# Weighted delta rule with a routed feed-forward: spreading U over the heads by DMA instead of by TensorE

## The chip, the cores and the metric

The kernel runs on one NeuronCore of a Trainium2 chip. The metric is the device time of one execution in microseconds (us), lower is better. A time that is quoted alone is the median of several runs.

## What is computed

One block with pre-normalization on x of 16 sequences x 512 tokens x 128 features: an attention-like layer (16 heads of 8 features) with a residual, then a mixture of 8 experts (2 per token) plus a shared expert, with a residual. The part that the change touches is the recurrence of the first layer, for each head, in chunks:

```python
def step(carry, xs):                       # W_t, W_avg: one 8x8 state per head
    KiT = jnp.swapaxes(Ki, -1, -2)
    T = jnp.tril(Bi @ KiT, k=-1)
    inv = jnp.linalg.inv(eyeC + T)
    Ui = inv @ (Vi - Bi @ W_t)             # new values
    W_new = W_t + KiT @ Ui
    W_avg_new = coef1 * W_avg + coef2 * W_t + KiT @ (Ui * w_i)
    O_i = Qi @ W_avg * a + Qi @ W_t * c + T_mat * (Qi @ KiT) @ Ui
...
x = x + attn(layernorm(x))                 # projections, convolution, norms, the recurrence, Wout
x = x + ffn(layernorm(x))                  # top-2 of 8 experts and a shared expert
```

## The kernel before, in words

The work is cut into 16 **steps**. A step holds 4 sequences and 128 tokens of each; its tokens are 4 **chunks** of 32 (j = 0 to 3), and a chunk is solved in two halves of 16. A step passes through the projections and the convolution (`prep`, `conv`), products of keys (`cross`, the gram matmuls), a triangular solve of 15 columns on VectorE (`solve`), the recurrence chunk by chunk, the output projection, and the feed-forward layer (45 pieces `ffn`, each into one of three PSUM banks).

Four steps overlap. No scheduler runs: `PLACES` (line 95) lists for each kind of work item the places of its copies on one common time line of 167 places a step, and `order()` (line 130) folds them modulo 167; the quotient says how many steps back the item's step lies (`lag`). Every engine walks this one list (`steps`, line 144) and issues its own part of each item in that order, so an engine that waits holds up all that stands behind it in the list. Waits are written out by hand as counts of semaphores.

The recurrence of a chunk, by items: `keys` turns K on TensorE; `stage` (GpSimd, line 1089) spreads K and Q over four heads or groups by two masks into KX and QX; `S` makes all scores in the bank ps_b, and VectorE scales them into ST; `u0`, `u1` (`new_values`, line 453) make the new values U of each half in ps_a: a matmul of X with minus the identity, then four products with the state Wm; ScalarE copies them to Uh; `w0`, `w1` add to the states in ps_w, and VectorE copies them out by head into Wm. `usum` (GpSimd, line 1100) adds the halves into UF and writes UZ, the weighted U. `rep` (`replicate`, TensorE line 487, VectorE line 915) lays U out for the scores: four matmuls of 128x128 with the constant repsel put a copy of UF for each of the four sequences into ps_b, and VectorE multiplies these by diagmask into UX, so that a row keeps only its heads. `O` (`outputs`, line 494) adds up in ps_b the state terms (Q with Wm, QZ with Zm) and, in 16 small matmuls, ST times UX. `Z` updates the averaged state from UZ. SyncE only loads x and stores the result (line 361), in a loop of its own.

```python
pe.wait_ge(u_summed, done(n.at(2 * NJ, 2 * j)))                  # replicate, TensorE
for b in range(GB):
    mm = pe.matmul(ps_b[:, b * P:(b + 1) * P], repsel[:, b, :], UF[:, :], start=True, stop=True)
...
dve.tensor_tensor(UX[:, :, :], ps_b[:, :].rearrange("p (b d) -> p b d", b=GB), over(diagmask, 1, GB),
                  ALU.mult).then_inc(ux_sb, 1)                   # replicate, VectorE
```

Of the kernel before, what the change touches and what calls it, by code (L numbers as in the profile page):

```python
# [8 lines left out]
ALU = mybir.AluOpType  # L9
# [3 lines left out]
P = 128  # L13
# [27 lines left out]
CONSTS = dict(ident=P, minus_ident=P, blockones=P, headsum=CT, headspread=P, repsel=GB * P, batchmask=GB, headmask=P,  # L41
              groupmask=P, diagmask=P, halfmask=HALVES,
# [9 lines left out]
def emptied(n, q):  # L52

    return done(n.at(per(PREP, "act"), turn(PREP, q)))

# [33 lines left out]
def per(items, who):  # L89
# [18 lines left out]
        prep=(17, 22, 27, 30, 38, 53, 69, 74, 85, 90, 98, 100, 104, 109, 113, 115),
        xn2=(352,),
        S=(186, 216, 250, 303),  # L110
        u1=(187, 221, 260, 302),
        Z=(217, 238, 268, 355),
        keys=(138, 190, 234, 269),
        usum=(191, 202, 251, 297),
        w1=(192, 240, 262, 330),
        rep=(195, 229, 266, 309),
        stage=(137, 196, 207, 285),
        conv=(32, 39, 41, 47),
        O=(200, 244, 281, 313),
        mix=(56,),  # L120
        cross=(57, 59, 65, 66, 68, 70, 76, 80, 87, 88, 96, 97, 103, 107, 116),
        inverse=(58,),
        route=(426,),
        osquare=(314,),
        osum=(317,),
        onorm=(323,),
        oT=(332,),
# [16 lines left out]
def steps(eng, body):  # L144
# [30 lines left out]
def delta_rule_moe_block(nc, x, consts, split, weights, out):  # L175
    with ExitStack() as ctx:
# [18 lines left out]
        def cut(whole, parts, name):  # L195
# [3 lines left out]
        ident, minus_ident, blockones, headsum, headspread, repsel, batchmask, headmask, groupmask, diagmask, halfmask = (  # L199
            cut(c_all, CONSTS, n) for n in list(CONSTS)[:11])  # L200
        repsel = repsel.rearrange("p (b t) -> p b t", b=GB)
# [46 lines left out]
        UF = sb("UF", P)  # L248
        UZ = sb("UZ", P)
        UX = sb("UX", GB, P)  # L250
# [4 lines left out]
        osq = UX.rearrange("p b d -> p (b d)")  # L255
# [30 lines left out]
        y_out = [sem(f"y_out{u}") for u in range(2)]  # L286
        split_in, w_high_in, weights_split = sem("split_in"), sem("w_high_in"), sem("weights_split")
# [3 lines left out]
        def count(name, engine):  # L291
# [6 lines left out]
        s_sb, w_sb, ux_sb, z_sb, o_summed, o_normed, x1_ready = (  # L298
            count(n, "dve") for n in ("s_sb", "w_sb", "ux_sb", "z_sb", "o_summed", "o_normed", "x1_ready"))
# [11 lines left out]
        prep_ps, k_ps, u_ps, s_ps, w_ps, rep_ps, o_ps, z_ps, oT_ps, xo_ps, ffn_ps = (  # L311
            count(n, "pe") for n in ("prep_ps", "k_ps", "u_ps", "s_ps", "w_ps", "rep_ps", "o_ps", "z_ps",
# [904 lines left out]
```

## Time and profile before

| | |
|---|---|
| median of 3 runs | 1477.15 us (1473.56 to 1478.34) |
| the profiled execution: its time, its span | 1472.02 us, 1470.2 us |
| TensorE (PE) busy | 1311.3 us, 89% |
| VectorE (DVE) busy | 1149.2 us, 78% |
| GpSimd (POOL) busy | 860.9 us, 59% |
| ScalarE (ACT) busy | 768.1 us, 52% |
| DMA packets, bytes | 5409, 16.28 MB |

PE, DVE, ACT, POOL are the compute engines; PEld is TensorE's loading of weights, beside its matmuls; SP is SyncE and SPq its queue, from which the transfers are issued. Busy times count an instruction from its start to its end. Matmuls overlap, so what one costs TensorE is the distance from its start to the start of the next. An fp32 matmul appears as two instructions, a transpose as one. In the table by stretches the columns are: the stretch, its length, busy us and instructions of PE, PEld, DVE, ACT and POOL, the clock granted to TensorE (1 is full), the DMA engines' share, and GB/s. In a timeline row stand start, duration, engine, line, operation, output<-inputs, count, and idle time before it with what ended it.

### The profile page before, as it was taken

The numbers are of one execution on the slowest core, as the hardware profiler recorded it, in microseconds if no ns is written. First come the engines' busy times: TensorE is split into PE (matmuls) and PEld (weight loads), VectorE is DVE, ScalarE is ACT, GpSimd is POOL, SyncE is SP. The second block draws the span as 40 slices with busy tenths as digits, with TensorE's granted clock in tenths as the row PEclk, the third lists the DMA queues.
The fourth block names the chain that finished last, engine by engine and source line by source line (L and its number), as shares of the span: only waits on it lengthen the run. The fifth ranks groups of instructions, "written<-read, shape, count | busy, mean of one in ns | idle before, by whom it ended". The sixth has DMA issues, their size and how long they took to land.

```text
span 1470.2 us, 44281 instructions
## 1 busy us (share of the span) xinstructions
PE 1311.3 (89%) x16560; PEld 993.9 (68%) x16560; DVE 1149.2 (78%) x2202; ACT 768.1 (52%) x1829; POOL 860.9 (59%) x1332
## 2 busy tenths in 40 slices
PE   2537699999999999999999999999999999999987
PEld 1123568677776868677686867777686777768776
DVE  4475879798897979798797979888797988977542
ACT  3223355656465555656465565645555565645354
POOL 0417366574756757474676657475674747567233
PEclk9998699999999999999999999999999999999999
DMA  3000000000000000000000000000000000000000
GB/s 155 0 8 2 1 2 2 16 2 17 2 17 2 17 2 2 16 3 19 2 16 2 2 16 2 17 2 19 2 16 2 2 17 2 10 2 9 2 8 8
DMA packets 5409, 16.28 MB, mean 11 GB/s; under 512 B 576, under 2 KB 576, under 8 KB 4800
## 3 DMA queue, kind: packets, MB, share of 16 engines
q1 hardware_dynamic: 5184, 13.28, 2.5%
q8 instruction: 141, 2.31, 0.7%
q14 instruction: 84, 0.69, 0.2%
HBM read 9.09 MB, written 4.19 MB: 9 GB/s over the span
## 4 chain that ended last, share of the span: by engine, by line
PE 39%; DVE 31%; issue 19%; ACT 6%; POOL 3%; DVEq 1%; ACTq 0%; POOLq 0%
DVE X L890 9%; DVE tmp L888 8%; PE ps_prep L432 6%; PE ps_f L393 6%; PE ps_f L395 4%; PE ps_f L394 4%; DVE cv L853 3%; PE ps_b L491 2%; PE ps_f L563 2%; PE ps_prep L427 2%; PE ps_f L564 2%; DVE xn L820 2%; DVE x2n L820 2%; DVE hid L997 2%; PE ps_w L476 1%
## 5 line engine op out<-in xcount | busy, mean ns | idle before, releaser
L997 DVE TENSOR_TENSOR hid<-silu,ps_f 128x512 f32<-128x512 f32 x240 | 164.2, 685 | 123.8 <-PE ps_f L395 96.8
L1105 POOL TENSOR_TENSOR UF<-Uh 128x128 f32<-128x128 f32 x64 | 36.8, 575 | 379.0 <-ACT Uh L682 379.0
L393 PE MATMUL ps_f<-x2T_high,w_low 128*128 128x512 f32 (+1 forms) x496 | 239.4, 483 | 16.6 <-DVE hid L997 13.4
L735 ACT ACTIVATE silu<-ps_f 128x512 f32<-128x512 f32 x240 | 141.3, 594 | 201.0 <-PE ps_f L395 141.8
L729 ACT ACTIVATE wsum<-ps_f,mixw 128x128 f32<-128x128 f32 x576 | 163.1, 369 | 126.7 <-PE ps_f L564 126.6
L890 DVE TENSOR_TENSOR X<-X,tmp 128x960 f32<-128x960 f32 (+14 forms) x240 | 203.1, 846 | 9.3 <-issue 4.7
L888 DVE TENSOR_TENSOR tmp<-G,X 128x960 f32<-128x960 f32 (+14 forms) x240 | 191.3, 797 | 21.3 <-POOL G L1086 13.2
L563 PE MATMUL ps_f<-w_all,hid 128*128 128x128 f32 x1024 | 200.3, 277 | 1.5 <-DVE hid L997 0.9
L564 PE MATMUL ps_f<-w_all,hid 128*128 128x128 f32 x1024 | 198.8, 276 | 0.0
L394 PE MATMUL ps_f<-x2T_low,w_high 128*128 128x512 f32 (+1 forms) x496 | 197.1, 397 | 0.0
L395 PE MATMUL ps_f<-x2T_high,w_high 128*128 128x512 f32 (+1 forms) x496 | 196.7, 397 | 0.0
L1096 POOL TENSOR_TENSOR KX<-K,c_all 128x128 f32<-128x128 f32 x256 | 167.3, 653 | 0.0
L563 PEld LDWEIGHTS ps_f<-w_all,hid 128*128 128x128 f32 x1024 | 156.3, 193 | 4.3 <-ACT wsum L729 1.6
L564 PEld LDWEIGHTS ps_f<-w_all,hid 128*128 128x128 f32 x1024 | 156.3, 193 | 0.0
L432 PE MATMUL ps_prep<-G,c_all 128*128 128x480 f32 x256 | 140.6, 632 | 15.8 <-POOL G L1086 8.8
L1086 POOL TENSOR_TENSOR G<-X,K 128x480 f32<-128x480 f32 (+14 forms) x240 | 152.5, 673 | 1.5
L1097 POOL TENSOR_TENSOR QX<-Q,c_all 128x128 f32<-128x128 f32 x256 | 153.2, 598 | 0.0
L393 PEld LDWEIGHTS ps_f<-x2T_high,w_low 128*128 128x128 f32 (+1 forms) x496 | 91.8, 185 | 72.4 <-DVE hid L997 28.3
L1114 POOL TENSOR_TENSOR wsum<-wsum 128x512 f32<-128x512 f32 x64 | 86.1, 1346 | 90.0 <-ACT wsum L729 90.0
L646 ACT COPY G<-ps_prep 128x480 f32<-128x480 f32 x128 | 71.7, 560 | 118.2 <-PE ps_prep L432 112.9
L394 PEld LDWEIGHTS ps_f<-x2T_low,w_high 128*128 128x128 f32 (+1 forms) x496 | 92.5, 186 | 23.8 <-issue 12.3
L395 PEld LDWEIGHTS ps_f<-x2T_high,w_high 128*128 128x128 f32 (+1 forms) x496 | 92.1, 186 | 23.9 <-issue 0.3
(130 smaller groups left out, 2572.3 us busy)
## 6 DMA issues: line engine op xcount, KB each, us to landing
xin<-in_x SPq DMA_DIRECT2D x16, 256.0 KB, 2.7
out_y<-x SPq DMA_DIRECT2D x16, 256.0 KB, 2.1
hid<-in_split SPq DMA_DIRECT2D x1, 1925.0 KB, 12.6
w_all<-in_weights SPq DMA_DIRECT2D x1, 1352.5 KB, 8.4
c_all<-in_consts SPq DMA_DIRECT2D x1, 1243.0 KB, 5.4
hid<-in_split SPq DMA_DIRECT2D x1, 256.0 KB, 5.6
```

Source lines behind the costliest of these rows:

```text
L393: pe.matmul(o, lhs[1], rhs[0], start=True, stop=False)
L394: pe.matmul(o, lhs[0], rhs[1], start=False, stop=False)
L395: return pe.matmul(o, lhs[0], rhs[0], start=False, stop=True)
L432: mm = pe.matmul(ps_prep[:, 0:GCOLS], blockones, G[:, r * GCOLS:(r + 1) * GCOLS], start=True, stop=True)
L563: pe.matmul(o, hid[:, e, cols], wdown[:, e, :], start=e % 4 == 0, stop=False, skip_group_check=True)
L564: mm = pe.matmul(o, hid[:, E + e // 2, cols], wdown[:, E + e, :], start=False, stop=e % 4 == 3, skip_group_check=True)
L729: ins = act.activation(wsum[:, j % 2, e, :], bank[:, (e % 4) * D:(e % 4 + 1) * D], ACT.Copy, scale=mixw[:, j, e:e + 1])
L888: solve_chain.step(dve.tensor_tensor(tmp[:, :, :, 0:m], over(Ts, 1, 2), over(Xu[:, :, :, s], 3, m), ALU.mult))
L890: ins = dve.tensor_tensor(Xu[:, :, :, s + 1:], Xu[:, :, :, s + 1:], tmp[:, :, :, 0:m], ALU.add)
L997: dve.tensor_tensor(hid[:, k, :], silu[:, k % 2, :], bank[:, :], ALU.mult).then_inc(ffn_dve, 1)
L1096: pool.tensor_tensor(KX[:, s, b], over(Kj[:, b], 1, 4), headmask.rearrange("p (h t) -> p h t", t=CT), ALU.mult)
L1097: pool.tensor_tensor(QX[:, s, b], over(Qj[:, b], 1, 4), groupmask.rearrange("p (h t) -> p h t", t=CT), ALU.mult)
```

## The change

U is no longer laid out by matmuls. SyncE issues, for each chunk, 16 transfers of 32 rows of 128 bytes from UF straight into the blocks of UX that are not zero; UX is zeroed once, and UX and UF have two buffers each. So that the blocks lie on whole groups of 32 partitions and 32 columns, the two masks of `stage` change places, and the 16 small matmuls of `O` write and read their 32 columns as four runs of 8 elements. The matmul with minus the identity becomes a transpose; U then has the other sign, and the weights of the output projection get a factor -1. VectorE's copy of the first half's state no longer waits for `O` of the chunk before. `osq` lies in ST instead of UX. SyncE walks the common list too: `load` and `store` are items with places. `PLACES` has 169 places a step and new numbers throughout.

```diff
-CONSTS = dict(ident=P, minus_ident=P, blockones=P, headsum=CT, headspread=P, repsel=GB * P, batchmask=GB, headmask=P,
-              groupmask=P, diagmask=P, halfmask=HALVES,
+CONSTS = dict(ident=P, blockones=P, headsum=CT, headspread=P, batchmask=GB, headmask=P,
+              groupmask=P, halfmask=HALVES,
...
-        usum=(191, 202, 251, 297),
-        rep=(195, 229, 266, 309),
-        O=(200, 244, 281, 313),
+        usum=(240, 241, 278, 332),
+        rep=(245, 279, 323, 357),
+        O=(256, 290, 326, 358),
+        load=(7,),
+        store=(592,),
...
-        UF = sb("UF", P)
+        UF = sb("UF", 2, P)
-        UX = sb("UX", GB, P)
+        UX = sb("UX", 2, GB, P)
...
+            def spread(n, j):
+                sp.wait_ge(u_summed, done(n.at(2 * NJ, 2 * j)))
+                plain(sp)
+                sp.wait_ge(o_ps, done(n.at(NJ, j - 2)))
+                plain(sp)
+                for a in range(4):
+                    cols = slice(CT * a, CT * (a + 1))
+                    for b in range(GB):
+                        sp.dma_start(UX[CT * a:CT * (a + 1), j % 2, b, cols],
+                                     UF[CT * b:CT * (b + 1), j % 2, cols]).then_inc(ux_in[j % 2], 16)
...
-                mm = pe.matmul(ps_a[:, 0:P], X[:, v, 0, j, :], minus_ident, start=True, stop=fresh,
-                               skip_group_check=True)
+                mm = pe.transpose(ps_a[:, 0:P], X[:, v, 0, j, :], ident)
...
-            def replicate(n, j):
-                pe.wait_ge(u_summed, done(n.at(2 * NJ, 2 * j)))
+            def outputs(n, s, v, j):
                 pe.wait_ge(s_sb, done(n.at(NJ, j)))
-                for b in range(GB):
-                    mm = pe.matmul(ps_b[:, b * P:(b + 1) * P], repsel[:, b, :], UF[:, :], start=True, stop=True)
-                mm.then_inc(rep_ps, 1)
-
-            def outputs(n, s, v, j):
-                pe.wait_ge(ux_sb, done(n.at(NJ, j)))
+                pe.wait_ge(ux_in[j % 2], spread_u(n, j))
                 pe.wait_ge(z_sb, done(n.at(NJ, j - 1)))
...
                 for g in range(4):
+                    heads = lambda ap: ap.rearrange("p (a g c) -> p g a c", a=4, g=4)[:, g]
                     for b, r in enumerate(rows):
-                        mm = pe.matmul(ps_b[r, 32 * g:32 * g + 32], ST[:, b, g, :], UX[:, b, 32 * g:32 * g + 32],
+                        mm = pe.matmul(heads(ps_b[r, 0:P]), ST[:, b, g, :], heads(UX[:, j % 2, b, :]),
...
+            dve.memset(UX[:, :, :, :], 0.0)
...
-                    dve.tensor_scalar(wout_s[:, :], wout, rmsw, None, ALU.mult).then_inc(ready, 1)
+                    dve.tensor_scalar(wout_s[:, :], wout, rmsw, -1.0, ALU.mult, ALU.mult).then_inc(ready, 1)
...
             def state(n, j, h):
-                dve.wait_ge(o_ps, done(n.at(NJ, j - 1)))
+                if h == 1:
+                    dve.wait_ge(o_ps, done(n.at(NJ, j - 1)))
...
-            def replicate(n, j):
-                dve.wait_ge(rep_ps, done(n.at(NJ, j)))
-                dve.wait_ge(o_ps, done(n.at(NJ, j - 1)))
-                dve.tensor_tensor(UX[:, :, :], ps_b[:, :].rearrange("p (b d) -> p b d", b=GB), over(diagmask, 1, GB),
-                                  ALU.mult).then_inc(ux_sb, 1)
...
             def stage(n, u, rs, j):
-                    pool.tensor_tensor(KX[:, s, b], over(Kj[:, b], 1, 4), headmask.rearrange("p (h t) -> p h t", t=CT), ALU.mult)
-                    pool.tensor_tensor(QX[:, s, b], over(Qj[:, b], 1, 4), groupmask.rearrange("p (h t) -> p h t", t=CT), ALU.mult)
+                    pool.tensor_tensor(KX[:, s, b], over(Kj[:, b], 1, 4), groupmask.rearrange("p (h t) -> p h t", t=CT), ALU.mult)
+                    pool.tensor_tensor(QX[:, s, b], over(Qj[:, b], 1, 4), headmask.rearrange("p (h t) -> p h t", t=CT), ALU.mult)
```

How the order moves, at two places. The first is TensorE's queue before `O` of a chunk, in the overlapped part. Before, the four matmuls of `replicate` (L491) stand a few rows ahead of the products of `outputs` (L501, L504, L508); the rows between are pieces of a projection and of the router:

```order
L491 MATMUL ps_b<-UF,c_all 128x128 x4
L393 MATMUL ps_prep<-xT_high,w_low 128x512
L394 MATMUL ps_prep<-xT_low,w_high 128x512
L395 MATMUL ps_prep<-xT_high,w_high 128x512
L393 MATMUL ps_f<-x2T_high,w_low 10x512
L394 MATMUL ps_f<-x2T_low,w_high 10x512
L395 MATMUL ps_f<-x2T_high,w_high 10x512
L501 MATMUL ps_b<-Wm,Q 32x128 x4
L504 MATMUL ps_b<-Zm,QZ 32x128 x4
L508 MATMUL ps_b<-UX,ST 32x32 x16
```

In the changed kernel, the end of the same stretch for chunk 0; L491, L495 are now `new_values` (of the next chunk already), L505 is `average`, L524 to L532 are `outputs`:

```order
L491 MATMUL ps_a<-c_all,X 128x128
L495 MATMUL ps_a<-Wm,X 32x128 x4
L423 MATMUL ps_f<-x2T_high,w_low 128x512
L424 MATMUL ps_f<-x2T_low,w_high 128x512
L425 MATMUL ps_f<-x2T_high,w_high 128x512
L505 MATMUL ps_z<-UZ,KTb 32x32 x16
L524 MATMUL ps_b<-Wm,Q 32x128 x4
L527 MATMUL ps_b<-Zm,QZ 32x128 x4
L532 MATMUL ps_b<-UX,ST 32x4x8 x16
```

The matmuls of `replicate` are gone, the new values take one instruction fewer, and `outputs` now follows work that does not depend on UX.

The second place is SyncE's queue in the loop. Before, one pass holds two steps:

```order
L365 ISA [waits xb_ready,xn_ready]
L365 DMA xin<-in_x 128x512
L369 ISA
L370 ISA [waits y_ready]
L370 DMA out_y<-x 128x512
```

In the changed kernel, one step; the spread of the previous step's chunk 3 and those of chunks 0, 1 and 2 stand around the store, each behind waits for `usum` and for `O` two chunks back:

```order
L379 DMA xin<-in_x 128x512
L389 ISA
L391 ISA [waits u_summed]
L396 DMA UX<-UF 32x32 [waits o_ps]
L396 DMA UX<-UF 32x32 x15
L389 REGISTER_ALU
L391 REGISTER_ALU [waits u_summed]
L396 DMA UX<-UF 32x32 [waits o_ps]
L396 DMA UX<-UF 32x32 x15
L383 REGISTER_ALU
L385 ISA [waits y_ready]
L385 DMA out_y<-x 128x512
```

SyncE's queue now has 64 short transfers a step beside the load and the store, in the order of the common list.

## Rows read from the trace of the kernel before

**Rows 1.** The page: span, and its part 1, busy time by engine.
```profile
span 1470.2 us, 44281 instructions
PE 1311.3 (89%) x16560; PEld 993.9 (68%) x16560; DVE 1149.2 (78%) x2202; ACT 768.1 (52%) x1829; POOL 860.9 (59%) x1332
```
**Rows 2.** Busy time by stretches: one step of the overlapped part.
```profile
761.00:846.00 85.00, 80.88 (x1062) 61.55 (x1061) 72.75 (x141) 48.34 (x117) 54.65 (x85) 1.00 0.03 8
```
**Rows 3.** The page, part 4: the chain that ended last, by engine.
```profile
PE 39%; DVE 31%; issue 19%; ACT 6%; POOL 3%; DVEq 1%; ACTq 0%; POOLq 0%
```
**Rows 4.** That chain in order of time, within one step: start, us, what.
```profile
622.86 0.89 PE ps_b L449 x8
...
629.04 0.39 PE ps_w L476 x32
...
637.64 1.09 DVE tmp L888
```
**Rows 5.** Groups of instructions by line: what the change removes or turns.
```profile
L491 PE MATMUL ps_b<-UF,c_all 128*128 128x128 f32 x512 | 72.0, 285 | 3.9 <-POOL UF L1105 1.9 <-DVE ST L898 1.0
...
L461 PE MATMUL ps_a<-c_all,X 128*128 128x128 f32 x256 | 55.4, 299 | 42.7 <-DVE X L890 31.5 <-DVE Wm L904 11.2
...
L918 DVE TENSOR_TENSOR UX<-ps_b,c_all 128x512 f32<-128x512 f32 x64 | 43.7, 683 | 6.7 <-PE ps_b L491 6.7
...
L439 PE MATMUL ps_a<-c_all,K 128*128 128x128 f32 x64 | 18.8, 293 | 0.2 <-ACT Uh L682 0.2
```
**Rows 6.** Timeline of PE in one step of the overlapped part.
```profile
930.47 1.05 PE L491 MATMUL ps_b<-UF,c_all 128*128 128x128 f32 x8
931.41 0.50 PE L393 MATMUL ps_prep<-xT_high,w_low 128*128 128x512 f32 x1
...
933.46 0.48 PE L508 MATMUL ps_b<-UX,ST 128*32 128x32 f32 x32
933.86 0.66 PE L552 MATMUL ps_f<-c_all,silu 128*128 128x128 f32 x4
934.36 0.39 PE L461 MATMUL ps_a<-c_all,X 128*128 128x128 f32 x2
...
935.03 0.50 PE L393 MATMUL ps_f<-x2T_high,w_low 128*128 128x512 f32 x1
...
935.83 0.39 PE L393 MATMUL ps_prep<-xT_high,w_low 128*128 128x512 f32 x1
...
984.23 0.27 PE L439 MATMUL ps_a<-c_all,K 128*128 128x128 f32 x1
984.33 0.39 PE L563 MATMUL ps_f<-w_all,hid 128*128 128x128 f32 x2
984.56 0.39 PE L564 MATMUL ps_f<-w_all,hid 128*128 128x128 f32 x2
```
**Rows 7.** Timeline of SyncE's queue: two of the first transfers.
```profile
0.88 0.39 SPq L355 DMA_DIRECT2D xin<-in_x  x1
1.33 0.42 SPq L356 DMA_DIRECT2D c_all<-in_consts  x1
```
**Rows 8.** The line of the stores (L370), its instructions and time to landing.
```profile
L370 SPq DMA_DIRECT2D out_y<-x x16: 332/350/361, 258.1 to 1467.7; - x16
...
DMA to landing us min/median/max: 2.0/2.1/2.5
```
**Rows 9.** The page, parts 3 and 6: a DMA queue, and the load of constants.
```profile
q1 hardware_dynamic: 5184, 13.28, 2.5%
...
c_all<-in_consts SPq DMA_DIRECT2D x1, 1243.0 KB, 5.4
```
**Rows 10.** Timeline of all engines: from the second half's new values to UF.
```profile
945.29 0.43 PE L466 MATMUL ps_a<-Wm,X 128*32 128x128 f32 x8
...
946.82 0.36 ACT L682 ACTIVATE Uh<-ps_a,c_all 128x128 f32<-128x128 f32 x1
...
947.40 0.46 POOL L1105 TENSOR_TENSOR UF<-Uh 128x128 f32<-128x128 f32 x1 [13.51 <-ACT Uh L682]
```

More of the change, by code:

```diff
@@ L54, in emptied, with spread_u @@
     return done(n.at(per(PREP, "act"), turn(PREP, q)))
+UX_DMA = 16 * GB * 4
+def spread_u(n, j):
+    return n.at(NJ // 2 * UX_DMA, (j // 2 + 1) * UX_DMA + 16)
 class Step:
@@ new lines @@
+        562, 563),
+        solve=(141, 149, 151, 160, 162, 164, 166, 167, 171, 175, 180, 183, 185, 186, 187, 190, 191, 196, 199, 200,
+        203, 205, 207, 212, 215, 216, 217, 219, 220, 221),
+        load=(7,),
+        Z=(255, 270, 309, 347),
+        stage=(179, 251, 257, 330),
+        S=(231, 271, 314, 350),
+        rep=(245, 279, 323, 357),
+        O=(256, 290, 326, 358),
+        osquare=(361,),
+        osum=(363,),
+        onorm=(367,),
+        w1=(234, 260, 303, 371),
+        oT=(373,),
@@ L286, in delta_rule_moe_block @@
         y_out = [sem(f"y_out{u}") for u in range(2)]
+        ux_in = [sem(f"ux_in{k}") for k in range(2)]
         split_in, w_high_in, weights_split = sem("split_in"), sem("w_high_in"), sem("weights_split")
@@ L369, in store, with body @@
                 sp.wait_ge(y_ready, done(n.at(NJ, NJ - 1)))
+                plain(sp)
                 sp.dma_start(out[n.at(1)], x1[:, u]).then_inc(y_out[u], 16)
-            load(Step(0, 1), 1)
-            load(Step(0, 2), 0)
-            with sp.Fori(2, STEPS - 3, 2) as t:
-                for u in range(2):
-                    load(Step(t, u + 1), 1 - u)
-                    store(Step(t, u).back(2), u)
-            load(Step(0, STEPS - 1), 1)
-            for n in range(STEPS - 4, STEPS):
-                store(Step(0, n), n % 2)
+            def spread(n, j):
+                sp.wait_ge(u_summed, done(n.at(2 * NJ, 2 * j)))
+                plain(sp)
+                sp.wait_ge(o_ps, done(n.at(NJ, j - 2)))
+                plain(sp)
+                for a in range(4):
[3 more added lines that the diff above has]
+                                     UF[CT * b:CT * (b + 1), j % 2, cols]).then_inc(ux_in[j % 2], 16)
+            def body(n, s, items):
+                for lag, item in items:
+                    kind, j = item[0], item[1]
+                    m, sm = n.back(lag), (s - lag) % SEGS
+                    u = sm % 2
+                    if kind == "load":
+                        load(m, u)
+                    elif kind == "store":
+                        store(m, u)
+                    elif kind == "rep":
+                        spread(m, j)
+            steps(sp, body)
             for s in y_out:
@@ L588, in body @@
                         state(m, sm, j, item[2])
-                    elif kind == "rep":
-                        replicate(m, j)
                     elif kind == "O":
@@ L1025, in body @@
                         state(m, j, item[2])
-                    elif kind == "rep":
-                        replicate(m, j)
                     elif kind == "Z":
```

74 lines of the change are left out of this document (32 added, 42 removed).

## The prediction

> **What bounds the kernel now.** I read the busy times first: TensorE is busy for 89% of the span, VectorE for 78%, nothing else is near [rows 1]. That is an average over filling, overlapped steps and emptying, so I next took one step of the overlapped part by itself: of 85.0 us TensorE is busy for 80.9, VectorE for 72.8, GpSimd for 54.7, at a full clock [rows 2]. TensorE has 5% to spare there and VectorE 14%. The chain of waits says which of the two the end hangs on: 39% of it is TensorE's, 31% VectorE's, 6% ScalarE's, 19% "issue", which are gaps between rows of these [rows 3]. In order of time it is TensorE for the first part of a step and then VectorE's solve, from about 637 us on [rows 4]. So both engines bound the kernel in turn: work taken from TensorE pays in full only where TensorE leads. DMA queues stand in no share of the chain.
>
> **What is removed from TensorE.** The four matmuls of `replicate` come out of all 64 chunks. From the start of the eight instructions to the start of the next row is 931.41 - 930.47 = 0.94 us [rows 6], so 64 x 0.94 = 60 us. The matmul with minus the identity becomes a transpose, 128 times: 55.4 / 128 = 0.43 us of busy time for its two instructions against 0.29 for the single one of a transpose of the same size [rows 5], so 128 x 0.14 = 18 us. Together 78 us. Step 0 runs while the kernel fills and TensorE waits anyway, so 15 of 16 parts count: 73 us, 4.9 us a step.
>
> **What is removed from VectorE.** 64 products into UX, 43.7 us [rows 5], by the same 15/16 41 us.
>
> **How much of that shortens the path.** If TensorE leads for 39 of the 39 + 31 parts of the chain that the two share, and VectorE for the rest, the gain is 0.56 x 73 + 0.44 x 41 = 59 us. The lower bound is 41 us (VectorE leads throughout), the upper 73 (TensorE does). I take 59, since rows 4 show the chain changing sides within one step.
>
> **What is added: a spread by transfers.** Its length decides the sign, and the trace of before has no transfer of this shape. It has two parts.
> - Issue. The first transfers follow each other on SyncE's queue 1.33 - 0.88 = 0.45 us apart and take 0.39 to 0.42 [rows 7]; those of the loop take 0.35 [rows 8], so 0.41 with the same gap of 0.06. They do not wait for each other's landing: the second starts 0.45 us after the first, while a transfer of this size lands 2 us after its issue. Sixteen need 15 x 0.41 = 6.2 us until the last one starts; bounds are 15 x 0.33 = 5.0 and 15 x 0.45 = 6.8 us, the shortest instruction without a gap and the widest distance.
> - Landing. A store of 256 KB lands 2.0 to 2.5 us after its issue [rows 8]. Part of that is moving: packets took 2.5% of 16 engines' span, 588 us for 5184, so 0.113 us each [rows 9], and a store of 128 rows is 8 on each engine, 0.9 us. A transfer of 4 KB has hardly any of it. So 1.1 to 2.5 us; I take 1.6, between the fixed part and the shortest store.
>
> A spread is thus 7.8 us from UF to the last landing, at least 6.1 and at most 9.3. Moving is no limit: 512 rows on 16 engines are 32 x 0.113 = 3.6 us, less than the issue.
>
> The Trainium skill speaks against such rows: "DMA: Bandwidth & Descriptors", section "Specifications", says that transfers below 512 bytes make the engines read, modify and write. No row here shows a row of 128 bytes being written, so it stands as a rival below.
>
> **Who waits for it.** `outputs` of each chunk on TensorE, and all that stands behind it there. Before the spread, U must become UF: the products with Wm start at 945.29 and take 0.36, UF ends at 947.86, so 2.2 us, of which 0.9 is ScalarE being occupied; without it 1.3 [rows 10]. With 1.75 in the middle UX is there 1.75 + 7.8 = 9.5 us after u1. What TensorE has to do meanwhile I add up from the new places:
> - Chunk 0, u1 at 232, O at 256: six triples of projection or gate matmuls at 0.80 or less (935.83 - 935.03 [rows 6]; I take 0.75, a second one of the same kind needs no first gap), three state updates at 0.39 [rows 4], two sets of four transposes at 0.50 (934.36 - 933.86), two new values at 0.67 - 0.14 = 0.53 (935.03 - 934.36 [rows 6]), one transpose of K at 0.1 (984.33 - 984.23). That is 7.8 us back to back, and 8.2 at the 95% at which TensorE runs in a step [rows 2]. UX is late by 1.3 us.
> - Chunk 3, u1 at 337, O at 358: six triples, one update, the scores at 0.89 [rows 4] and 16 matmuls of the down projection at 0.22 (984.56 - 984.33 [rows 6]), 9.35 us and 9.85 at 95%. UX is in time.
> - Chunks 1 and 2 have 40 places each, some 16 us or more by the same prices. In time.
>
> So 1.3 us a step, 15 x 1.3 = 20 us. The bounds are nothing, and 74 us: UX 2.2 + 9.3 = 11.5 us after u1 is 3.3 us late at chunk 0 and 1.65 at chunk 3, 15 x 4.95.
>
> **Edits that I cost at nothing.** SyncE's queue: four spreads are 4 x 7.8 = 31 of some 80 us; the store stands behind chunk 0's spread, its result being ready 22 places earlier, and the load stands 33 places ahead of `ln1`, far more than the 2.5 us of the slowest store [rows 8]. If a spread were late, load and store would be, too. The exchanged masks have the same shapes. GpSimd now does `usum` of chunks 0 and 1 in a row, so it stands still until u1 of chunk 1, with `stage` behind it; TensorE needs that only at `S` of chunk 1, 21 places later. The zeroing of UX lies beside the first loads. The constants are 768 of 2486 columns shorter, at best 31% of a load of 5.4 us [rows 9]. The copies of 0.40 us of small matmuls in `outputs` (933.86 - 933.46 [rows 6]) now touch runs of 8 elements; no row shows such an operand, between nothing and twice the time, 64 x 0.40 = 26 us; I take nothing, since the elements are as many.
>
> **Sum.** 1472.0 - 59 + 20 = 1433 us for the profiled execution. It lies 5 us below the median of the runs (1477.15), so 1438 us for the median.
>
> **Rivals.**
> - *The spread is too slow (slower than before).* TensorE stands still at `outputs` of chunks 0 and 3. The gain of 59 us is used up when the two are late by 59 / 15 = 3.9 us a step together, which is so when UX comes 11.0 us after u1, a spread of 9.2 us: 0.45 us a transfer and a landing of 2.4 are enough. At the upper bound the time is 1477 - 59 + 74 = 1492 us. For it: all bounds come from transfers issued singly, none from 64 in a row; against it: the two spreads that are tight are given just about their length by the places.
> - *TensorE's whole gain arrives.* The new places leave VectorE's solve beside feed-forward work, and no spread is late: 1477 - 73 = 1404 us. For it: TensorE's 95% [rows 2]. Against it: VectorE's share of the chain [rows 3].
> - *VectorE leads.* It keeps 72.8 - 2.7 = 70 us of work a step against TensorE's 80.9 - 4.9 = 76, in other places; if every wait falls on its side, 1477 - 41 + 20 = 1456 us. If the spread is late besides, it is no change.
> - *Short rows cost twice.* The engines' moving grows from 3.6 to 7.2 us a spread and ends after the issue: some 1 us later, 15 x 1.0 = 15 us, 1453 us. The Trainium skill's rule named above would act like this; in the loop the trace has only the loads and stores, with rows of 2 KB, so it neither supports nor excludes it.
> - *The change doesn't do what it says:* small matmuls with runs of 8 elements take twice as long and return 26 us: 1464 us.
>
> **How the numbers follow.** About 0.3% is what a measurement can tell from no change: 1473 to 1482 us. Chances: forecast 0.48, TensorE's whole gain 0.18, VectorE leads 0.08, short rows 0.05, slower small matmuls 0.04, the slow spread 0.17 (of it 0.02 ending within 0.3%). Faster 0.48 + 0.18 + 0.08 + 0.05 + 0.04 = 0.83, of which I move 0.05 to "same" for two of these falling together: faster 0.78, same 0.07, slower 0.15. The range runs from 1392 (the whole gain, and 12 us more if the new places also take a fifth of the 85.0 - 80.9 = 4.1 us that TensorE stands still in each of 15 steps [rows 2]) to 1488, among the slow spread's times.
>
> **What would show it.** In the changed profile: no row of `replicate`; the transposes as one instruction each; 1024 transfers on SyncE's queue about 0.41 us apart that land within 2 us; TensorE waiting for UX in about one row a step, at chunk 0, for 1 to 2 us; about 2.5 us less from step to step than the 85.0 of rows 2. I am wrong if the transfers are more than 0.45 us apart, if TensorE waits for UX at chunks 1 and 2 too, or if the distance of steps falls by less than 1 us without such a wait.

## The result, and the profile after

The changed kernel is slower: 1570.49 us, the median of 4 runs (1568.08 to 1575.11), against 1477.08 of the kernel before beside it; the ratio is 1.064, with a 95% interval of 1.0608 to 1.0672. The forecast was 1438 us, and the range ended at 1488.

The page of the changed kernel: the span, busy time by engine, the chain that ended last, and a DMA queue.

```profile
span 1573.2 us, 44070 instructions
...
PE 1302.8 (83%) x15920; PEld 952.9 (61%) x15920; DVE 1102.8 (70%) x2139; ACT 770.5 (49%) x1829; POOL 829.9 (53%) x1332
...
q1 hardware_dynamic: 54336, 17.15, 4.5%
...
PE 27%; POOL 25%; issue 21%; SPq 14%; DVE 6%; DMA 3%; ACT 2%; POOLq 1%; DVEq 0%; ACTq 0%
```

VectorE has lost 46 us, about what L918 was [rows 1, 5], and TensorE has 640 instructions fewer. But TensorE's busy time has fallen by 8.5 us only, where the prediction had 78, and the chain has changed hands: TensorE and VectorE held 70% of it [rows 3] and hold 33% now; SyncE's queue, which stood in no share, has 14%, the transfers 3%, and GpSimd 25%. Little of GpSimd's share is the adding of U itself (UF, 19 us or 1.2% of the span); most of it is what stands around that in GpSimd's queue, the sums of the feed-forward layer (wsum), the products G, and KX and QX.

The line of the new transfers (L396): issue durations in ns, who waited for them (us, times), and the time to landing.

```profile
L396 SPq DMA_DIRECT2D UX<-UF x1024: 507/591/1874, 100.6 to 1495.0; - x171
...
who waited for it (us, times):
  PEld ps_b L524: 63.9, 24
  PE ps_b L524: 53.1, 24
  PEld ps_b L532: 11.6, 3
  PE ps_b L532: 11.2, 3
...
DMA to landing us min/median/max: 1.6/1.7/3.3
```

An issue takes 0.59 us, where 0.41 was predicted; the landing takes 1.7, where 1.6 was. SyncE's queue in one step, in order of time, a spread to a row:

```profile
723.08 10.89 SPq L396 DMA_DIRECT2D UX<-UF  x16
734.32 0.36 SPq L385 DMA_DIRECT2D out_y<-x  x1
735.00 10.99 SPq L396 DMA_DIRECT2D UX<-UF  x16
```

The first of these belongs to a chunk 0. TensorE's timeline from u1 of that chunk (L495) to its `outputs` (L524 to L532), and then the `outputs` of the three chunks behind it:

```profile
721.00 0.43 PE L495 MATMUL ps_a<-Wm,X 128*32 128x128 f32 x8
...
730.81 0.46 PE L505 MATMUL ps_z<-UZ,KTb 128*32 128x32 f32 x32
735.18 0.43 PE L524 MATMUL ps_b<-Wm,Q 128*32 128x128 f32 x8 [3.91 <-DMA UX<-UF]
735.42 0.46 PE L527 MATMUL ps_b<-Zm,QZ 128*32 128x128 f32 x8
735.64 0.66 PE L532 MATMUL ps_b<-UX,ST 128*32 128x32 f32 x32
736.23 0.80 PE L423 MATMUL ps_f<-x2T_high,w_low 128*128 128x512 f32 x1
...
753.25 0.43 PE L524 MATMUL ps_b<-Wm,Q 128*32 128x128 f32 x8
...
753.71 0.48 PE L532 MATMUL ps_b<-UX,ST 128*32 128x32 f32 x32
754.12 0.50 PE L423 MATMUL ps_f<-x2T_high,w_low 128*128 128x512 f32 x1
...
772.57 0.42 PE L524 MATMUL ps_b<-Wm,Q 128*32 128x128 f32 x8 [2.00 <-DMA UX<-UF]
...
791.07 0.65 PE L524 MATMUL ps_b<-Wm,Q 128*32 128x128 f32 x8 [4.11 <-issue]
```

From u1 to the first issue are 723.08 - 721.00 = 2.1 us, the sixteenth issue begins 10.89 - 0.59 = 10.3 us later, and it lands after 1.7: 14.1 us from u1 to UX. TensorE had 10.3 us of other work until it stood still (735.18 - 3.91 - 721.00), so it is 3.9 us late at chunk 0. In this step chunk 1 (753.25) is in time, chunk 2 is 2.0 us late, chunk 3 4.1.

Chunk 2 is late for a reason of its own besides. ScalarE has its Uh (L704) ready at 752.16, but GpSimd is then busy with work that stands ahead of `usum` in the common list, and adds UF (L1121) only after it:

```profile
751.79 0.37 ACT L704 ACTIVATE Uh<-ps_a,c_all 128x128 f32<-128x128 f32 x1 [0.52 <-PE ps_a L495]
...
754.30 4.56 POOL L1102 TENSOR_TENSOR G<-X,K 128x480 f32<-128x480 f32 x5
758.82 0.46 POOL L1121 TENSOR_TENSOR UF<-Uh 128x128 f32<-128x128 f32 x1
```

UF starts 6.7 us after Uh there; over the steps the median is 6.6 us at chunk 2 and 0.2 to 0.5 at the others. The groups of L524 and L532 on TensorE have 114.8 + 15.0 = 129.8 us of such idle time in front of them:

```profile
L524 PE MATMUL ps_b<-Wm,Q 128*32 128x128 f32 x480 | 29.2, 319 | 114.8 <-issue 61.7 <-DMA UX<-UF 53.1
...
L532 PE MATMUL ps_b<-UX,ST 128*32 128x32 f32 x2048 | 35.5, 215 | 15.0 <-DMA UX<-UF 11.2 <-issue 3.8
```

What "issue" names here is the same wait, where the profile finds no releaser; it ends when the last transfer lands. And there is a second loss, which the prediction doesn't have. The granted clock by stretches, around that wait at chunk 0 and over one step (columns as in rows 2):

```profile
731.30:735.00 3.70, 0.00 (x0) 0.00 (x0) 3.31 (x5) 1.93 (x5) 3.02 (x6) 1.00 0.05 7
...
736.00:737.00 1.00, 1.00 (x25) 0.84 (x16) 0.00 (x0) 0.27 (x1) 1.00 (x4) 0.50 0.07 8
737.00:738.00 1.00, 1.00 (x17) 0.35 (x18) 0.00 (x0) 0.08 (x1) 1.00 (x3) 0.50 0.11 20
738.00:739.00 1.00, 1.00 (x34) 0.84 (x29) 0.47 (x1) 0.51 (x1) 1.00 (x4) 0.50 0.04 4
739.00:740.00 1.00, 1.00 (x19) 0.59 (x17) 0.45 (x2) 0.00 (x0) 1.00 (x4) 0.98 0.03 4
...
849.00:939.00 90.00, 79.83 (x1003) 59.01 (x1003) 68.29 (x133) 47.90 (x115) 52.72 (x84) 0.94 0.05 11
```

TensorE stands still for 3.7 us, and after that its clock is at 0.50 of full, 1.2 GHz instead of 2.4, for three microseconds in which it is busy throughout, and after the wait of 2.0 us at chunk 2 it is at 0.50 again, from 773.2 to 776.2. A step has a mean clock of 0.94 where it had 1.00 [rows 2]. That is how TensorE can be as busy as before with less to do: the row at 736.23 takes 0.80 us where one at full clock takes 0.50. The Trainium skill ("TensorE: Matmul & The Clock Gate", part 1) says that the clock steps between these two levels by how busy the array has been; the rows agree.

### The profile page after: what moved, and what is told of

It is laid out like the page before. It is cut to its first block, busy times and chain, and to the rows that moved or that the text cites. A ratio compares the mean times of both kernels' runs of the same rounds, so it can differ in the third digit from the quotient of the medians.

```text
span 1573.2 us, 44070 instructions
## 1 busy us (share of the span) xinstructions
PE 1302.8 (83%) x15920; PEld 952.9 (61%) x15920; DVE 1102.8 (70%) x2139; ACT 770.5 (49%) x1829; POOL 829.9 (53%) x1332
## 4 chain that ended last, share of the span: by engine, by line
PE 27%; POOL 25%; issue 21%; SPq 14%; DVE 6%; DMA 3%; ACT 2%; POOLq 1%; DVEq 0%; ACTq 0%
SPq L396 14%; PE ps_f L423 4%; POOL wsum L1130 4%; POOL G L1102 4%; PE ps_f L424 3%; PE ps_f L425 3%; DMA UX<-UF 3%; POOL wsum L1131 2%; POOL KX L1112 2%; PE ps_prep L462 2%; POOL QX L1113 2%; POOL wsum L1133 2%; POOL wsum L1132 2%; PE ps_f L587 2%; PE ps_f L588 1%
## 5 line engine op out<-in xcount | busy, mean ns | idle before, releaser
L423 PE MATMUL ps_f<-x2T_high,w_low 128*128 128x512 f32 (+1 forms) x496 | 249.4, 503 | 25.4 <-issue 10.5
L911 DVE TENSOR_TENSOR tmp<-G,X 128x960 f32<-128x960 f32 (+14 forms) x240 | 210.0, 875 | 22.1 <-POOL G L1102 14.7
L587 PE MATMUL ps_f<-w_all,hid 128*128 128x128 f32 x1024 | 207.1, 285 | 2.0 <-DVE hid L1015 0.9
L424 PE MATMUL ps_f<-x2T_low,w_high 128*128 128x512 f32 (+1 forms) x496 | 205.9, 415 | 0.0
L588 PE MATMUL ps_f<-w_all,hid 128*128 128x128 f32 x1024 | 203.8, 282 | 0.0
L913 DVE TENSOR_TENSOR X<-X,tmp 128x960 f32<-128x960 f32 (+14 forms) x240 | 193.1, 804 | 5.2
L1121 POOL TENSOR_TENSOR UF<-Uh 128x128 f32<-128x128 f32 x64 | 40.6, 634 | 285.4 <-ACT Uh L704 267.6
L587 PEld LDWEIGHTS ps_f<-w_all,hid 128*128 128x128 f32 x1024 | 162.9, 200 | 5.6 <-ACT wsum L751 4.2
L588 PEld LDWEIGHTS ps_f<-w_all,hid 128*128 128x128 f32 x1024 | 161.8, 199 | 0.0
L927 DVE TENSOR_TENSOR Wm<-ps_w,c_all 128x512 f32<-128x512 f32 x128 | 87.5, 684 | 94.9 <-PE ps_w L505 94.8
L1112 POOL TENSOR_TENSOR KX<-K,c_all 128x128 f32<-128x128 f32 x256 | 143.5, 560 | 4.9 <-issue 3.7
L1113 POOL TENSOR_TENSOR QX<-Q,c_all 128x128 f32<-128x128 f32 x256 | 136.4, 533 | 0.0
L524 PE MATMUL ps_b<-Wm,Q 128*32 128x128 f32 x480 | 29.2, 319 | 114.8 <-issue 61.7
```

The lines of the kernel that those rows point to most:

```text
L423: pe.matmul(o, lhs[1], rhs[0], start=True, stop=False)
L424: pe.matmul(o, lhs[0], rhs[1], start=False, stop=False)
L587: pe.matmul(o, hid[:, e, cols], wdown[:, e, :], start=e % 4 == 0, stop=False, skip_group_check=True)
L588: mm = pe.matmul(o, hid[:, E + e // 2, cols], wdown[:, E + e, :], start=False, stop=e % 4 == 3, skip_group_check=True)
L911: solve_chain.step(dve.tensor_tensor(tmp[:, :, :, 0:m], over(Ts, 1, 2), over(Xu[:, :, :, s], 3, m), ALU.mult))
L913: ins = dve.tensor_tensor(Xu[:, :, :, s + 1:], Xu[:, :, :, s + 1:], tmp[:, :, :, 0:m], ALU.add)
```

## Experiments

All ratios are to the kernel before, in runs on the same chip as the experiment.

**Four transfers instead of sixteen** (e1_four), to see whether the number of issues is what costs:

```diff
-for a in range(4):
-    for b in range(GB):
-        sp.dma_start(UX[CT*a:CT*(a+1), j % 2, b, cols], UF[CT*b:CT*(b+1), j % 2, cols])
+for b in range(GB):
+    cols = slice(CT * b, CT * (b + 1))
+    sp.dma_start(UX[:, j % 2, b, cols], UF[:, j % 2, cols])
```

> The changed kernel, but the spread is 4 transfers of 128 rows of 128 bytes in place of 16 of 32 rows: the same bytes and the same number of rows, a quarter of the instructions on SyncE's queue. It leaves out the right places of U's blocks (they land in other partitions), nothing else. Theory 'the spread is too long because each transfer costs SyncE about 0.63 us': issue falls from 10.7 us to 1.5 to 2.5 us, UX lands 4 us after UF, outputs no longer waits, the clock stays at full, and the time is 1400 to 1430 us. Rival 'the new order is worse by itself': 1540 to 1580 us, with the waits somewhere else. Rival 'it is the short rows that take the time': the spread stays near 12 us and the time at 1570 us.

1437.07 us, ratio 0.9728 [0.9711, 0.9746], 7 us above the range of the first theory and far from the others. The line of the transfers:

```profile
L395 SPq DMA_DIRECT2D UX<-UF x256: 464/601/1658, 100.5 to 1358.9; - x128
```

An issue of 128 rows takes 0.60 us, as one of 32 rows does. So it is a price per transfer, and a quarter of the transfers turns 1.064 into 0.973.

**The new order alone** (e2_neworder): the kernel before, with `replicate` and its constants kept, under the new places.

```diff
-PLACES = dict(...)
+PLACES = dict(...)
...
-dve.wait_ge(o_ps, done(n.at(NJ, j - 1)))
+if h == 1:
+    dve.wait_ge(o_ps, done(n.at(NJ, j - 1)))
```

> The kernel before (matmuls of replicate, minus identity) with the new table of places, and with the relaxed wait of VectorE's state copy that this order needs. Theory 'the spread is too long': without a spread the new order does no great harm, 1450 to 1500 us. Rival 'the new order is worse by itself': 1540 us or more.

1504.16 us, ratio 1.0184 [1.0167, 1.0201], 4 us above the range of the first theory: the order is no gain in itself, it costs 27 us where `replicate` stays.

**The spread through device memory** (e3_dram): UF is stored in one transfer, and four loads bring it into UX; the result is the reference's.

```diff
+sp.dma_start(scratch[j % 2], UF[:, j % 2, :]).then_inc(u_out, 16)
+sp.wait_ge(u_out, n.at(16 * NJ, 16 * (j + 1)))
 for a in range(4):
-    for b in range(GB):
-        sp.dma_start(UX[CT*a:CT*(a+1), j % 2, b, cols], UF[CT*b:CT*(b+1), j % 2, cols])
+    sp.dma_start(UX[CT*a:CT*(a+1), j % 2, :, cols], scratch[j % 2][:, cols].rearrange("(b q) c -> q b c", b=GB))
```

> The changed kernel, but the spread goes through a scratch tensor in device memory: one store of UF (128 rows of 512 bytes), a wait for its landing, then four loads (32 rows, each of 4 runs of 128 bytes) into the four groups of partitions of UX. Same result. Theory 'each transfer's issue': store 0.4 + 2.1, four loads 4 x 0.6 + 1.9, in sum 6.8 us instead of 12.4; UX is then late by about 0.5 us at chunk 0 and in time at chunk 3; 1410 to 1450 us. Rival 'any way through transfers is too long here' (two landings one after the other): above 10 us, and 1500 us or more. Rival 'new order': 1540 us or more.

1436.38 us, ratio 0.9738 [0.9708, 0.9767]: faster than both kernels. One spread on SyncE's queue:

```profile
702.20 0.34 SPq L394 DMA_DIRECT2D u_scratch<-UF  x1
703.84 1.74 SPq L399 DMA_DIRECT2D UX<-u_scratch  x4
```

And the group of the first products of `outputs` on TensorE, whose idle time over the whole span stands behind the bar:

```profile
L527 PE MATMUL ps_b<-Wm,Q 128*32 128x128 f32 x480 | 26.1, 288 | 2.5 <-DVE ST L924 2.5
```

The store takes 0.34 us to issue and the loads 0.43 each. They start 1.6 us after the store, whose landing SyncE waits for, and land after 1.7 (medians). UX is complete some 4.6 us after the first issue, in spite of the way through device memory, and TensorE doesn't wait for it.

**`outputs` later** (e4_late): `O` of chunk 0 moved from place 256 to 267 and of chunk 3 from 358 to 364, with what depends on them and other items by a few places.

```diff
-O=(256, 290, 326, 358),
+O=(267, 290, 326, 364),
```

> The changed kernel with its spread as it is, but outputs of chunk 0 is moved 11 places and outputs of chunk 3 six places later in the common list, with what hangs on them (the state copy and stage that wait for it, the square, its sum, the norm and the output projection). Theory 'the spread is too long for its place': the waits of TensorE at outputs fall from 8 us a step to under 3, the clock falls less often, and the time is 1420 to 1490 us. Rival 'the new order is worse by itself' or 'the transfers disturb the engines': 1540 to 1580 us as before, the waits only change place.

A miss: 1659.45 us, ratio 1.1226 [1.1193, 1.1259]. TensorE's idle time, ahead of `outputs`, of the scores, and of the transposes of xn and o:

```profile
L476 PE MATMUL ps_b<-QX,KX 128*128 128x128 f32 x512 | 87.9, 325 | 50.4 <-ACT o L707 50.4
...
L521 PE MATMUL ps_b<-Wm,Q 128*32 128x128 f32 x480 | 26.2, 291 | 58.6 <-DMA UX<-UF 37.4 <-issue 21.2
...
L440 PE MATMUL ps_prep<-c_all,xn 128*128 128x128 f32 x64 | 12.2, 322 | 56.1 <-DVE xn L840 43.3 <-DVE w_all L808 12.8
...
L541 PE MATMUL ps_b<-c_all,o 128*128 128x128 f32 x64 | 11.0, 296 | 29.4 <-DVE o L950 29.4
```

The wait at `outputs` is more than halved (129.8 to 58.6), but the scores of the next chunk need ps_b, which is full until `o` is copied out, and `turn_o` needs all of `o`: this arrangement has no room behind `outputs` either.

**The clock kept up** (e5_filler): the changed kernel with dummy matmuls on TensorE ahead of the wait.

```diff
 pe.wait_ge(s_sb, done(n.at(NJ, j)))
+for _ in range({0: 14, 3: 10}.get(j, 0)):
+    pe.matmul(ps_b[:, P:2 * P], ident, blockones, start=True, stop=True, skip_group_check=True)
 pe.wait_ge(ux_in[j % 2], spread_u(n, j))
```

> The changed kernel, with 14 dummy matmuls of 128x128 on TensorE ahead of the wait of `outputs` at chunk 0 and 10 at chunk 3 (into the part of ps_b that the scores have left; they change no result), about 14 x 0.22 = 3.1 and 2.2 us at full clock, which is less than those waits of 3.3 to 4.0 and 1.2 to 4.3 us. T1, part of the loss is the clock that falls to half after a wait: the waits shrink to less than a microsecond each, the granted clock rises from 0.93 to 0.97 or more, and the time falls by 3 to 5 us a step, to 1495 to 1530 us. T2, the loss is the waits alone: the clock may rise, but the time stays at 1560 to 1580 us.

1535.34 us, ratio 1.0408 [1.0384, 1.0432], 5 us above the range of T1; two steps by stretches:

```profile
768.00:855.00 87.00, 81.15 (x1044) 61.13 (x1046) 69.43 (x135) 47.33 (x114) 52.76 (x83) 1.00 0.05 11
855.00:944.00 89.00, 82.66 (x1049) 62.73 (x1045) 68.07 (x133) 47.62 (x114) 52.87 (x83) 0.98 0.05 11
```

The spreads are as long as ever, but the clock stays up (0.98 over the profiled execution, against 0.93), and 35 us come back by giving TensorE useless work. They are about the price of the falling clock; the rest is the waits themselves.

**The transposes alone** (e6_turn): the kernel before, with this part of the change only.

```diff
-mm = pe.matmul(ps_a[:, 0:P], X[:, v, 0, j, :], minus_ident, start=True, stop=fresh, skip_group_check=True)
+mm = pe.transpose(ps_a[:, 0:P], X[:, v, 0, j, :], ident)
...
-dve.tensor_scalar(wout_s[:, :], wout, rmsw, None, ALU.mult)
+dve.tensor_scalar(wout_s[:, :], wout, rmsw, -1.0, ALU.mult, ALU.mult)
```

> The kernel before with one part of the change alone: the matmul with minus the identity is a transpose, and the output projection's weights have the factor -1. The prediction gave this 128 x 0.14 = 18 us of TensorE's time. T1, as predicted, TensorE and VectorE bound the kernel in turn: 0.56 x 17 = 9 us less, 1464 to 1471 us. T2, TensorE leads throughout: 17 us less, 1458 to 1462 us. T3, new values lie in VectorE's part of the chain and nothing comes of it: 1474 to 1480 us.

1474.3 us, ratio 0.9991 [0.9978, 1.0004]: nothing, as T3 has it. The group of the transposes:

```profile
L461 PE MATMUL ps_a<-c_all,X 128*128 128x128 f32 x128 | 38.6, 302 | 46.2 <-DVE X L889 33.0 <-DVE Wm L903 13.2
```

Its busy time falls by 16.8 us, where 18 were predicted; the idle time in front of it, until VectorE has X or Wm ready, goes from 42.7 [rows 5] to 46.2. In all TensorE's busy time falls by 14.0 us (1311.3 to 1297.3), and its waits for VectorE's X, Wm, hid, x2n and ST grow by 12.2 (67.4 to 79.6).

**The old order with the short spread** (e7_oldorder): as e3_dram, with the places of the kernel before and `load` and `store` put in.

```diff
-u1=(232, 250, 286, 337),
-O=(256, 290, 326, 358),
+u1=(226, 261, 300, 342),
+O=(240, 284, 321, 354),
```

> The changed kernel with the spread through device memory (one store of UF, four loads), but with the order of the kernel before, into which only load and store are put; between the second new values and `outputs` lie 14, 23, 21 and 12 places of the common list. T1, the new order costs 27 us by itself, as the experiment with the order alone has it, and a spread of 4.7 us fits into the old gaps: faster than with the new order, 1405 to 1430 us. T2, the new order costs that only where nothing needs its gaps; 12 and 14 places hold about 4 to 5 us of TensorE's work against 1.75 + 4.7 = 6.5 us: TensorE waits about 2 us at two or more outputs of a step, and the time is 1440 to 1490 us.

1514.59 us, ratio 1.0258 [1.0234, 1.0283], beyond the upper end even for the second theory. TensorE's groups of the first products of the feed-forward layer and of `outputs`:

```profile
L423 PE MATMUL ps_f<-x2T_high,w_low 128*128 128x512 f32 (+1 forms) x496 | 240.6, 485 | 43.6 <-ACT silu L757 17.8 <-DVE hid L1015 15.3 <-issue 10.5
...
L524 PE MATMUL ps_b<-Wm,Q 128*32 128x128 f32 x480 | 26.9, 297 | 61.4 <-issue 40.2 <-DMA UX<-u_scratch 21.2
```

Even 4.6 us don't fit into the old gaps (61.4 us of waits), so it is the new order that makes room for a spread.

**Longer spreads, made to measure** (e8_more8, e9_more16): e3_dram with 8 or 16 small loads (of 64 or of 32 bytes a row) between the store and the four that matter.

```diff
+for k in range(MORE):
+    sp.dma_start(spare[0:CT, j % 2, k, :], scratch[j % 2][0:CT, 0:16]).then_inc(ux_in[j % 2], 16)
```

> The changed kernel with the spread through device memory, with 8 further small loads (32 rows of 64 bytes into a spare buffer that nothing reads) between the store and the four that matter: at 0.43 us each the spread takes 4.7 + 3.5 = 8.2 us, close to the 7.8 that the prediction gave it. T1, its account of the gaps is right: UX comes 1.75 + 8.2 = 9.95 us after u1, 1.7 us late at chunk 0, just in time at chunk 3, and the kernel takes 15 x 1.8 = 27 us more than without the extra loads: 1455 to 1475 us. T2, the gaps are wider than it said: 1434 to 1445 us. T3, the gaps are narrower, or TensorE's clock falls after such waits too: 1480 to 1530 us.

1453.03 us, ratio 0.983 [0.9771, 0.9888], between the ranges of T2 and T1 (its runs lie from 1442.72 to 1461.67). A spread is 9.2 us long, 1 us more than planned (medians: 7.5 to the start of the last issue, 1.7 to land). TensorE's wait at the first products of `outputs` comes to 27.4 us:

```profile
L531 PE MATMUL ps_b<-Wm,Q 128*32 128x128 f32 x480 | 26.2, 291 | 27.4 <-DMA UX<-u_scratch 13.7 <-issue 13.2 <-DVE ST L928 0.3
```

> The spread through device memory with 16 further small loads (32 rows of 32 bytes into a spare buffer that nothing reads) ahead of the four that matter. At 0.45 us each, which eight of them took in the run with 8, the spread takes 4.7 + 7.2 = 11.9 us, about the 12.4 of the changed kernel, but from device memory and not from SBUF to SBUF. T1, the length of the spread is all that matters: TensorE waits for UX at chunks 0 and 3 by 7 us a step, its clock falls after it, and the time is 1545 to 1575 us. T2, the transfers from SBUF to SBUF cost something besides their length (they disturb the engines, or the clock falls for another reason): 1490 to 1530 us.

1647.12 us, ratio 1.1169 [1.114, 1.1198], outside of both theories, because the spread was longer than planned: 11.5 us to the start of the last issue and 1.8 to land, 13.3 us, which is 1.5 more than in the changed kernel by the same measure (10.1 + 1.7 = 11.8). One such spread on SyncE's queue:

```profile
759.29 0.34 SPq L396 DMA_DIRECT2D u_scratch<-UF  x1
760.91 8.72 SPq L400 DMA_DIRECT2D spare<-u_scratch  x16
769.68 1.85 SPq L403 DMA_DIRECT2D UX<-u_scratch  x4
```

And TensorE's group at `outputs`, which waits 179 us where the changed kernel's waits 115:

```profile
L531 PE MATMUL ps_b<-Wm,Q 128*32 128x128 f32 x480 | 31.7, 344 | 179.0 <-issue 91.9 <-DMA UX<-u_scratch 87.1
```

**No spread at all** (e10_none in the new order, e11_oldnone in the old): what there was to gain.

```diff
-pe.wait_ge(ux_in[j % 2], spread_u(n, j))
...
-pool.wait_ge(ux_in[j % 2], spread_u(n, j - 2))
...
-sp.dma_start(UX[CT*a:CT*(a+1), j % 2, b, cols], UF[CT*b:CT*(b+1), j % 2, cols])
```

> The changed kernel without any spread and without the waits for it (left out: UX stays zero, so the inner product of `outputs` adds nothing). It is what the change could give at most in its own order. T1, a spread of 4.7 us through device memory is wholly hidden: 1430 to 1440 us, the time of that kernel. T2, that spread still costs something, and the prediction's gain of 59 us is there without it: 1405 to 1425 us.

1439.37 us, ratio 0.9756 [0.9731, 0.9781], the same as with the spread through device memory, which is thus wholly hidden (T1). Busy time by engine, with the same number of matmul instructions as in the changed kernel:

```profile
PE 1252.7 (87%) x15920; PEld 903.9 (63%) x15920; DVE 1101.9 (77%) x2139; ACT 761.7 (53%) x1829; POOL 843.8 (59%) x1332
```

> The same without any spread (left out: the inner product of `outputs`), in the order of the kernel before, with load and store put in. T1, the old order has no fault but its short gaps: 1405 to 1430 us, 27 us less than without a spread in the new order, which is what the new order cost by itself. T2, what VectorE is relieved of is all that counts, since the transposes alone gave nothing: 1430 to 1442 us in either order. T3, the old order is tied to the work that was taken out of it: 1445 to 1500 us.

1470.94 us, ratio 0.9978 [0.9964, 0.9991]: in the old order the removal of `replicate` gains next to nothing (T3). About a step of e10_none by stretches:

```profile
800.00:880.00 80.00, 75.85 (x999) 55.35 (x1000) 67.46 (x133) 46.45 (x113) 52.55 (x83) 1.00 0.03 9
```

And of e11_oldnone:

```profile
845.00:929.00 84.00, 76.57 (x1013) 56.79 (x1011) 69.92 (x136) 47.98 (x116) 56.17 (x84) 1.00 0.03 8
```

From step to step it is 81 us in the one and 84 in the other (medians), and TensorE has some 76 us to do in both. In the old order 4.3 us of work were taken from it (80.88 to 76.57), and it stands still for most of them: 7.4 us of 84 instead of 4.1 of 85 [rows 2].

**Sixteen transfers from device memory** (e12_dram16): the shape of the changed kernel's transfers, another source.

```diff
+sp.dma_start(scratch[j % 2], UF[:, j % 2, :]).then_inc(u_out, 16)
+sp.wait_ge(u_out, n.at(16 * NJ, 16 * (j + 1)))
...
-                 UF[CT*b:CT*(b+1), j % 2, cols])
+                 scratch[j % 2][CT*b:CT*(b+1), cols])
```

> The changed kernel with its 16 transfers of 32 rows of 128 bytes a spread, but from device memory, into which one transfer has put UF before (0.34 us to issue, the first load 1.6 us after it). T1, what an issue takes depends on the memory at the ends of the transfer and not on its rows: 0.42 us each instead of 0.59, so the 16 take 16 x 0.46 = 7.4 us and now and then 1 us of standstill, and the spread is 1.6 + 7.4 - 0.4 + 1.7 = 10.3 us, in spite of the additional step shorter than the 11.8 of the changed kernel; between the run with 8 extra loads (9.2 us, 1453 us) and that kernel: 1475 to 1520 us. T2, the 128-byte rows set it: 0.59 us each, the spread takes 1.6 + 11.8 = 13.4 us and the time is 1630 to 1660 us.

1518.93 us, ratio 1.0278 [1.0237, 1.032], within the range of T1. The line of the transfers:

```profile
L400 SPq DMA_DIRECT2D UX<-u_scratch x1024: 302/421/1862, 102.2 to 1436.4; - x171
```

The same 32 rows of 128 bytes take 0.42 us to issue from device memory and 0.59 from SBUF. The spread, a store more, is still 52 us of kernel time cheaper.

## Why the prediction was wrong, point by point

| kernel, new order | spread: to the start of the last issue + landing (medians), us | TensorE's idle time at `outputs`, us (chunks 0, 2, 3) | time, us |
|---|---|---|---|
| no spread (e10_none) | none | 3.4 (0, 0, 3.4) | 1439.4 |
| four transfers (e1_four) | 1.8 + 1.8 | 3.4 (0, 0, 3.4) | 1437.1 |
| store and four loads (e3_dram) | 2.9 + 1.7 | 2.5 (0, 0, 2.5) | 1436.4 |
| with 8 loads more (e8_more8) | 7.5 + 1.7 | 31.3 (21.9, 0.3, 9.1) | 1453.0 |
| store and sixteen loads (e12_dram16) | 9.5 + 1.7 | 80.3 (48.0, 3.2, 29.1) | 1518.9 |
| **the change** | 10.1 + 1.7 | 129.8 (58.0, 17.5, 54.3) | 1570.5 |
| with 16 loads more (e9_more16) | 11.5 + 1.8 | 198.2 (79.3, 34.7, 83.5) | 1647.1 |

The time follows the length of the spread: up to 4.6 us it is hidden, from 9.2 on it is not, whether it comes from SBUF or from device memory. That the slow spread decides is shown; it stood among the rivals with 0.17, and its upper bound was too low. From e12_dram16 to the change 0.6 us of spread cost 52 us, which is steeper than below (33 us for each us, from 9.2 to 11.2) and above (51). The idle time at `outputs` accounts for it: it grows by 49.5 us there, because chunk 2, which waits over 0.5 us at 3 of its 16 `outputs` in e12_dram16, does so at 15 in the change, and chunk 3 waits 25 us more in all. Where chunk 2 has waited, TensorE comes to its standstill at chunk 3 sooner after u1: after 10.8 us in the change instead of 11.9 in e12_dram16, and after 10.2 in e9_more16, whose transfers come from device memory (medians). So the step does not call for a cost of transfers inside SBUF besides their length; that there is none is not shown.

- **The step that failed: the price of an issue.** "Those of the loop take 0.35, so 0.41 with the same gap of 0.06", with 0.45 as the widest. Measured: 0.59 and a gap of 0.04, and 58 issues of over 0.9 us, in 56 of the 64 spreads (the longest 1.87). Sixteen take 10.1 us to the start of the last, not 6.2, and the bound of 6.8 is passed by half. Every row that I took the bounds from had device memory at one end; e1_four and e12_dram16 show that this, not the rows of a transfer, makes the difference. The long issues all begin within 0.4 us of a packet of the queues that load instructions; that the one causes the other wasn't tried. With 10.1 in the prediction's own sum UX comes 1.75 + 10.1 + 1.6 = 13.45 us after u1, 5.25 us late at chunk 0 and 3.6 at chunk 3, and the time is 1477 - 59 + 15 x 8.85 = 1551 us: this step alone turns the sign.
- **Landing** was right: 1.7 us against 1.6.
- **What TensorE has to do meanwhile** was somewhat low: 10.3 us at chunk 0 against 8.2, since its work takes 9.3 us instead of 7.8 and it waits 1.0 us for others there. Two errors of opposite sign, then: UX comes 14.1 us after u1 instead of 9.5, and is 3.9 us late instead of 1.3. Chunk 3 is late by 4.1 and chunk 2 by 2.0, both predicted in time. For chunk 2 a second link was wrong: the prediction had 1.75 us from u1 to the first issue at every chunk, and there it is 759.51 - 751.29 = 8.2 us, because `usum` waits in GpSimd's queue.
- **A term that was missing: the clock.** I costed waits at their length. They also take TensorE to half its clock for some microseconds: 35 us, by e5_filler. By busy time it is somewhat more: the same 15920 instructions keep TensorE busy for 1302.8 us in the change and for 1252.7 in e10_none.
- **The gain** was put at 59 us by shares of the chain; it is 1477 - 1439 = 38 us without any spread (36 against the kernel before on the same chip), under the bound of 41. The same removal in the old order gains 4.5 us, the transposes alone nothing measurable. What TensorE saved at the new values turned for the most part into waiting for VectorE (e6_turn). A share of the chain told what it ended on and not what taking work away there is worth.
- **The sum, with the measured terms:** 38 instead of 59 gained is +21; the waits cost 1535 - 1439 = 96 instead of 20, +76; the clock 35 instead of nothing. 1438 + 21 + 76 + 35 = 1570 us. It closes by construction, since the terms are differences of e10_none, e5_filler and the change. The split between waits and clock rests on e5_filler, where the dummy matmuls may hold up a product by a little; the profiles, as a second view, divide the 135 us between the spans of e10_none and the change into 50 of longer busy time and 85 of standing still.
- **Costed at nothing, and right:** small matmuls with runs of 8 elements are 0.41 us apart (754.12 - 753.71) as the copies of 0.40 were [rows 6]. The transposes are one instruction each, and no wait in the list of waits names the load or the store.
- **Short rows cost twice** did not show in the time, and the moving was costed far too high. The packets of the changed kernel's trace, sorted by size, take 0.012 us for a row of 128 bytes and 0.099 for one of 2 KB, so the 512 rows of a spread are 0.4 us on 16 engines; the 3.6 us of the prediction came from the mean packet of 0.113. Per byte the short row takes 1.9 times as long as the one of 2 KB. The Trainium skill's rule on transfers below 512 bytes ("DMA: Bandwidth & Descriptors", Specifications) names that size as the least for full rate, and the trace agrees that these shorter rows move more slowly; that the engines read before they write is seen in no run. It bears on nothing here, because issue, not moving, was the limit.
- **Slips of the working that change nothing:** 984.56 - 984.33 [rows 6] is 0.23 and not 0.22, and what TensorE has to do at chunk 3 adds up to 9.3 us with the one and 9.5 with the other, not 9.35. By the places 563 and 592 the result is ready 29 places ahead of the store, not 22.

## What to carry to other kernels

Count transfers before bytes: when a spread stands on the path of a chunk, each transfer costs its issue, that price is read only from transfers with the same memories at both ends, and four large transfers through device memory can beat sixteen small ones inside SBUF. A gap that a fixed order leaves is worth what it holds in that order: work taken out paid only where the order was remade, and waits of 2 to 4 us on TensorE were paid a second time in its clock. A step that feeds a transfer stands in a queue, too: look at what its engine does ahead of it. Where the price is unknown, bound it by a row of another kind only with a wide margin, and ask how steep the time is beyond the break-even: here each further us of spread cost 33 to 51 us, and more where a third chunk began to wait.

## What the runs showed that was not expected

- A transfer from SBUF to SBUF takes 0.59 to 0.60 us to issue on SyncE's queue, with 32 rows or with 128; from device memory to SBUF 0.42 to 0.43, from SBUF to device memory 0.34.
- The way through device memory, a store, its landing and four loads, takes 4.6 us; sixteen transfers inside SBUF take 11.8.
- After a wait of 3.9 us TensorE ran at 0.50 of its clock for over 3 us although it was busy throughout; 24 useless matmuls a step made the kernel 35 us faster.
